# Chunk weights of a tile pair side by side in DRAM: two broadcast reads of 8 KB pieces in place of four of 4 KB

### Which function is being tuned?

```python
kc = k.reshape(B, NH, C, SPLIT, HD)          # C = 16 chunks, SPLIT = 64
vc = v.reshape(B, NH, C, SPLIT, HD)
scores = jnp.einsum('bhqd,bhckd->bhcqk', q, kc) * scale
w = jax.nn.softmax(scores.astype(jnp.float32), axis=-1).astype(q.dtype)
chunk_out = jnp.einsum('bhcqk,bhckd->bhcqd', w, vc)
sum_w = w.sum(axis=-1, keepdims=True)
combined = (chunk_out * sum_w).sum(axis=2)
total = sum_w.sum(axis=2)
out = combined / (total + 1e-09)
```

### What was edited?

The scratch's axes are now (buffer, row in 8, tile of the pair, query) where they were (buffer, tile of the pair and row in 16, query). The two rows that the same 64 partitions need for a pair's two tiles lie next to each other, 8 KB in one piece, and the two tiles of a buffer lie next to each other in each partition too. So a pair takes two reads of 64 pieces of 8 KB, 512 KB each. The four writes of a head keep their size, with their 2 KB rows 8 KB apart in the scratch where they were 4 KB apart. VectorE's wait counts 32 for a pair where it counted 64.

```diff
                                 half, odd = divmod(j, 2)
-                                sp.dma_start(weight_rows[i % 2, odd * CQ:(odd + 1) * CQ, half * BANK:(half + 1) * BANK],
+                                sp.dma_start(weight_rows[i % 2, :, odd, half * BANK:(half + 1) * BANK],
                                              r_rows[32 * j:32 * j + CQ, :]).then_inc(wr_in, 16)
...
                             for k in range(2):
-                                for odd in range(2):
-                                    row = weight_rows[i % 2, odd * CQ + 2 * a + k, :]
-                                    sp.dma_start(weight_ring[a % 2][HD * k:HD * k + HD, odd, :],
-                                                 row.partition_broadcast(HD)).then_inc(wt_in[a % 2], 16)
+                                rows = weight_rows[i % 2, 2 * a + k, :, :].rearrange("o q -> (o q)")
+                                sp.dma_start(weight_ring[a % 2][HD * k:HD * k + HD, :, :].rearrange("p o q -> p (o q)"),
+                                             rows.partition_broadcast(HD)).then_inc(wt_in[a % 2], 16)
...
                     if odd == 0:
-                        dve.wait_ge(wt_in[a % 2], ((h0 + i) * 2 + a // 2 + 1) * 64)
+                        dve.wait_ge(wt_in[a % 2], ((h0 + i) * 2 + a // 2 + 1) * 32)
...
-    weight_rows = nc.dram_tensor("weight_rows", (2, 2 * CQ, T), F32, kind="Internal").ap()
+    weight_rows = nc.dram_tensor("weight_rows", (2, CQ, 2, T), F32, kind="Internal").ap()
```

### What did one profiled run look like?

The page is one execution under the profiler, slowest core; times in us unless marked ns, Lnnn a source line. Parts: engine busy times, 40 slices in busy tenths (PEclk is TensorE's granted clock), DMA queues, the critical chain, the costliest instruction groups (busy, mean ns, idle before and its releaser), DMA issues.

```text
span 2389.4 us, 31619 instructions
## 1 busy us (share of the span) xinstructions
PE 2035.7 (85%) x10080; PEld 1173.6 (49%) x10080; DVE 1417.3 (59%) x2400; ACT 1000.6 (42%) x1422; POOL 569.0 (24%) x543
## 2 busy tenths in 40 slices
PE   6899999986896899997868999999869779999975
PEld 3444444433683555555634444444337645555554
DVE  5677777854516576662357777777553366566422
ACT  2444444441233666652225444444312245656511
POOL 0000000000000487685110000000000026787832
PEclk7899999999786899998859999999979879999988
DMA  2266665566200000000413656666670000000015
GB/s 87 58 144 144 135 141 136 127 148 163 101 1 5 5 10 5 1 1 28 133 50 77 143 133 139 147 143 144 143 224 2 1 9 5 5 6 1 1 48 151
DMA packets 84844, 187.98 MB, mean 79 GB/s; under 512 B 17697, under 2 KB 46754, under 8 KB 83106
## 3 DMA queue, kind: packets, MB, share of 16 engines
q1 hardware_dynamic: 83650, 183.76, 31.2%
q0 software_dynamic: 1024, 2.10, 0.3%
HBM read 178.47 MB, written 8.91 MB: 78 GB/s over the span
## 4 chain that ended last, share of the span: by engine, by line
PE 44%; DMA 14%; DVE 14%; issue 10%; ACT 9%; SPq 5%; POOL 3%; DVEq 0%; ACTq 0%; POOLq 0%
DMA V<-weight_rows 8%; PE PS L761 5%; DMA weight_rows<-r_rows 5%; PE PS L901 4%; PE PS L941 3%; PE PS L961 3%; PE PS L791 3%; SPq L509 3%; DVE EE L1854 3%; PE PS L944 3%; PE PS L1132 2%; DVE mx L1824 2%; PE PS L856 2%; PE PS L729 2%; POOL Esum L2320 2%
## 5 line engine op out<-in xcount | busy, mean ns | idle before, releaser
L1824 DVE TENSOR_REDUCE mx<-PS 128x8 f32<-128x512 f32 x512 | 330.2, 684 | 191.4 <-PE PS L729 186.8
L1454 ACT ACTIVATE EE<-PS 128x1024 f32<-128x1024 f32 x256 | 262.0, 1023 | 284.2 <-PE PS L751 283.1
L1854 DVE TENSOR_TENSOR EE<-EE,V 128x1024 f32<-128x1024 f32 x256 | 308.9, 1217 | 103.5 <-DMA V<-weight_rows 103.0
L791 PE MATMUL PS<-EE,Vlater 128*64 128x512 f32 x1024 | 281.3, 630 | 70.1 <-DVE EE L1854 69.3
L2320 POOL TENSOR_TENSOR Esum<-Esum,EE 128x512 f32<-128x512 f32 (+3 forms) x320 | 337.0, 1082 | 16.8 <-POOL Esum L2320 10.7
L1956 DVE TENSOR_REDUCE mrow<-PS 128x1 f32<-128x512 f32 (+3 forms) x384 | 206.3, 552 | 128.0 <-PE PS L904 100.4
L2274 POOL TENSOR_TENSOR U<-xn,norm_aff 128x1024 f32<-128x1024 f32 x2 | 4.7, 2355 | 1163.9 <-DVE QA L2245 1163.9
L746 PE MATMUL PS<-QA,KA 128*128 128x512 f32 x512 | 200.3, 473 | 9.0 <-ACT EE L1454 7.9
L729 PE MATMUL PS<-KA,QA 128*128 128x512 f32 x512 | 182.1, 434 | 8.2 <-DVE KB L1808 2.7
L1531 ACT ACTIVATE EE<-PS 128x1024 f32<-128x1024 f32 (+2 forms) x192 | 139.3, 738 | 117.3 <-PE PS L944 114.7
L751 PE MATMUL PS<-QB,KB 80*128 80x512 f32 x512 | 164.7, 403 | 0.0
(11 more groups left out here) (304 smaller groups left out, 3433.8 us busy)
## 6 DMA issues: line engine op xcount, KB each, us to landing
V<-weight_rows SPq DMA_DIRECT2D x512, 256.0 KB, 5.0
EE<-in_w SPq DMA_DIRECT2D x48, 192.0 KB, 2.7
V<-in_Wg SPq DMA_DIRECT2D x4, 1024.0 KB, 6.2
EE<-in_Wu SPq DMA_DIRECT2D x4, 1024.0 KB, 11.4
EE<-in_Wd SPq DMA_DIRECT2D x4, 1024.0 KB, 13.3
sorted_out<-U SPq DMA_DIRECT2D x12, 256.0 KB, 3.1
wo<-in_wo SPq DMA_DIRECT2D x5, 512.0 KB, 4.1
wq_s<-in_wq SPq DMA_DIRECT2D x17, 128.0 KB, 2.9
```

Of the source, the lines that this page charges most:

```text
L791: mm = pe.matmul(PS[HD * half:HD * half + HD, bank * BANK:(bank + 1) * BANK], V0[i // GH % 2][:, t, :], EE[i % 2][:, t, half * BANK:(half ...
L1454: act.activation(EE[i % 2][:, t, :], banks(0), ACT.Exp, scale=QSCALE).then_inc(s["p2_exp"], 1)
L1824: dve.tensor_reduce(mx[:, t, half * 8:half * 8 + 8], banks(5 + x % 2, BANK).rearrange("p (c k) -> p c k", c=8), AX, ALU.max).then_inc(s["p ...
L1854: dve.tensor_tensor(EE[i % 2][:, t, :], EE[i % 2][:, t, :], weight_ring[a % 2][:, odd, :], ALU.mult).then_inc(p3_mul, 1)
```

### How fast was the old version?

| | |
|---|---|
| median of three runs | 2394.54 us (2387.73 to 2403.1) |
| the profiled execution's own time | 2391.32 us |
| its span | 2389.4 us |
| PE busy | 2035.7 us (85%) |
| DVE busy | 1417.3 us (59%) |
| ACT busy | 1000.6 us (42%) |
| POOL busy | 569.0 us (24%) |
| mean granted TensorE clock | 0.909 |
| chain that ended last, by engine | PE 44%, DMA 14%, DVE 14%, issue 10%, ACT 9%, SPq 5% |
| in that chain: reads of the weights, writes of the rows, issues on line 509 | 8%, 5%, 3% |

### What did the forecast say?

It took the 220 GB/s read rate, not the issues, to bound the first-layer weight loads behind VectorE's 103.0 us of waits. Saving 0 to 0.3 us in 42 loads, likeliest 6 us in all, gave 2388 us, range 2355 to 2401.

### Faster or slower?

New time over old: 0.9951, so close to no change.

The changed kernel took 2384.61 us (median of 20 runs, 2375.94 to 2392.67) where the kernel before took 2398.07 us (20 runs, 2383.76 to 2411.32) beside it. The ratio is 0.9951, with a 95% interval of 0.9933 to 0.9969: about 12 us faster. Made again later, the same comparison gave 0.9971 (0.9943 to 0.9998).

What follows compares the result with a forecast made beforehand.

Steps and rivals of the forecast that it cites:

- fewer issues would bring nothing: First-layer chunk-weight loads: dropping two of four issues, about 0.6 us each, does not make the last byte land sooner.
- the rate would stay: Chunk-weight broadcasts stay near 220 GB/s, likelier limited by 64 partitions or one repeated row than by 4 KB pieces.
- the last term: Chunk-weight loads: fewer completions and slightly less per piece save 0 to 0.3 us in 42 loads, likeliest 6 us.
- The fear on the slow side: Row writes queue behind larger pieces, 0.3 us in each of 32 heads, 2404 us; slower by over 1%: chance 0.05.

### Why was the prediction right, and where it was not?

The prediction was 2388 us with a range of 2355 to 2401, most likely within 1%. The kernel took 2384.61 us, 0.49% less than before. The forecast gain was 6 us from 2394.54 us, the measured one about 12 us from 2398.07 us, so the two times lie closer together than the two gains.

**Main cause.** A head's first pair of tiles gets its weights 0.3 to 0.4 us sooner: from the first issue to the last landing the load took 7.05 us in the mean over 26 regular heads (7.15 us in a second trace) where it took 7.49. Each such head is shorter by what its first load lands earlier. From one head's write of its rows to the next head's, the second head took 31.51 us before and 30.86 us after; its load landed 12.73 and 12.08 us after that write; the rest is 18.78 us in both. The 26 heads together took 803.6 us before and 785.9 us after. The earlier landings (12.75 us after the write before, 12.34 in the mean now) account for 26 x 0.41 = 10.7 us of these 17.7. The two profiled executions themselves differ by 6.0 us only (2391.32 and 2385.31): what follows the last head's write, nearly all of it untouched by the change, took 652.8 us in the one and 661.1 in the other, at a mean granted clock of 0.88 and 0.87. Over all nine traces this stretch took 652.6 to 661.4 us, so it says nothing of the change.

**The rest is the granted clock of TensorE.** It fell from 2.4 to 1.2 GHz for a short while in five of these heads before and in one after. In four of the five TensorE had just stood idle for 1.9 to 2.4 us until VectorE had multiplied by weights that came late; in the fifth, and in the one after the change, it had stood idle for 2.1 us until another result of VectorE (`QA`) was there. The fifth head of the first batch, in the chain of waits of the kernel before and of the changed one, and the engines' busy time in that head (window, its us, busy us of PE, PEld, DVE, ACT, POOL, granted clock, busy share and rate of the transfers):

```profile
231.06 1.24 DVE EE L1854
232.30 0.14 issue
232.43 1.08 PE PS L791 x4
233.51 5.27 PE PS L761 x32
```

```profile
231.14 1.24 DVE EE L1853
232.38 0.14 issue
232.51 1.08 PE PS L790 x4
233.59 3.57 PE PS L760 x32
```

```profile
216.90:249.93 33.03, 29.95 (x134) 13.46 (x133) 22.48 (x34) 12.78 (x15) 0.00 (x0) 0.95 0.58 132
```

```profile
218.00:248.28 30.28, 28.27 (x134) 13.15 (x133) 22.47 (x34) 12.76 (x15) 0.00 (x0) 1.00 0.65 142
```

The 32 matmuls of the chunk sums take 5.27 us with the drop and 3.57 without it, 1.7 us more, and the head is longer by that beside its later load. Four drops fewer are some 6.6 us. 10.7 and 6.6 make 17.3 of the 17.7 us. In the second trace of the change, with three drops, the heads gained 9.7 us: 26 x 0.24 = 6.2 from landings and 2 x 1.65 = 3.3 from drops. How many drops a run has differs from run to run, and that the shorter wait spared them is argued and not shown, so this part is less sure than the first. What the prediction had not in its sum at all is this second term.

**That fewer issues would bring nothing was right.** The first piece of a load starts 1.24 us after the first issue before and 1.23 after the change, and the transfers then never run dry. With two reads in place of four and the old 4 KB pieces the kernel was slower than before (ratio 1.0033), in part because its first piece starts only at 1.38 us; with four reads of 8 KB pieces, each to 32 partitions and with its first piece at 0.94 us, it was faster than with two (0.9875 against 0.9951).

**That the rate would stay was right, and why.** Between the landing of the first and the last read of a pair, taken at the eighth of a read's 16 parts, it was 214 GB/s before and 216 after. Many pieces read from one row are no limit at this rate: with each read going to all 128 partitions, in a kernel that leaves out half of the rows, the pieces came at up to 397 GB/s, a 4 KB piece took 164 ns instead of 307, and the load 5.19 us. The Trainium skill ("SBUF — State Buffer", the section on the DMA port swizzle) says that partitions 0 to 63 reach 8 of 16 ports, at most about 218 GB/s; the measured 214 and 216 agree.

**The step that failed** is the last term: "fewer completions and slightly less per piece", 0 to 0.3 us a load, likeliest 6 us in all. Its size was 0.34 to 0.44 us a load, and neither of its two sources is what brought it. A piece of 8 KB took 0.62 us in the median where one of 4 KB took 0.31, so nothing was saved per piece. The number of completions is a small part at most: in the slower kernel with two reads of 4 KB pieces a load took 6.13 us from its first piece to its last landing, where it took 6.20 before and 5.79 after the change. What changed is how evenly a read ends. It is done when the last of its 16 parts has landed. The eighth part of a pair's last read lands at 6.86 us before and at 6.83 and 6.92 after, about the same; but from the first to the last part it took 0.82 us before and 0.36 after. Of this gain 0.25 us is the spread of the first fifteen parts (0.57 and 0.32). The other 0.2 us is the sixteenth: in six of the 26 heads before it came 0.3 to 1.1 us behind the fifteenth, and after the change, in both traces, never more than 0.1 us. In all five traces with 4 KB or 2 KB pieces to 64 partitions the spread of fifteen parts is 0.53 to 0.60 us, in all three with 8 KB pieces 0.32 to 0.36. With 4 KB pieces to 128 partitions it is 0.86, and with four reads of 8 KB pieces the sixteenth came 0.6 and 1.0 us late in two heads, so the piece is not all that decides. The Trainium skill ("DMA: Bandwidth & Descriptors", the section on why a DMA increments its semaphore by 16) says that the engines of one transfer finish independently and that only the full count of 16 means that all data has landed; the 16 landings of each read in these traces agree.

**The fear on the slow side** was that row writes would queue behind larger pieces, at 0.3 us a head. From the first issue of a head's writes to the first issue of its loads 5.26 us passed before and 5.30 and 5.36 us after: 0.04 to 0.1 us.

**What stays open** is the layout's own share. With rows as neighbours in the scratch but four reads of 4 KB pieces the kernel took 0.9959 and, measured a second time, 0.9986 of the time before. Its loads landed 0.15 and 0.13 us earlier after the write than before, where the whole change brought 0.41 and 0.24, and its 26 heads took 797.2 and 798.5 us, against 803.6 before and 785.9 and 793.9 with the change: a third to a half of the gain. From head to head the landings scatter so that each of these means is uncertain by some 0.1 us, so the layout's share may also be nothing. The intervals of the layout alone (0.9936 to 0.9981, 0.996 to 1.0011) and of the whole change (0.9933 to 0.9969, 0.9943 to 0.9998) overlap. Why smaller pieces end less evenly, and why one part at times comes late, was not tried.

### What carries over to other kernels?

When a load feeds a wait, look at its first piece, its rate and its last landing, one by one: issues that were quicker than the transfers they started brought nothing here by going, and in the chain their time passed to the transfer behind them. What a read reaches in partitions set its rate here (64 against 128: 214 against up to 397 GB/s), and among reads to 64 partitions or fewer the size of the piece went with how evenly they ended. Several short reads of large pieces (32 pieces of 8 KB, first piece at 0.94 us) beat few long ones here. A drop of the granted clock cost a head 1.65 us beside the wait ahead of it, so a shorter wait ahead of matmuls may be worth more than itself.

### What did the runs show of the hardware that was not expected?

- An issue's time and the start of its first piece depend on the shape of the read: 0.31 us and 0.94 us for 32 partitions with one piece each, 0.45 and 1.24 for 64 partitions with one piece each, 0.58 and 1.38 for 64 partitions with two pieces each, and 0.34 and 0.98 for 128 partitions with one piece each. More pieces alone do not make an issue longer.
- Twice the rate gave back less than it seemed to promise. With reads to 128 partitions the stretch from the first issue of a head's row writes to the first issue of its loads went from 5.26 to 3.13 us and the load from 7.49 to 5.19, 4.4 us a head, but a regular head shrank only from 30.91 to 29.40 us: VectorE then waited for loads in 14 places instead of 42.
